# LSH-biased attention: coefficient rows fetched by bucket as bytes, a 1,792/256 split, and split value matmuls

### What is the reference?

```python
h = gelu(layernorm(frames @ W.T + b) * gamma + beta)
# attention, on the normed h; E = 256, S = 4096, NB = 64 buckets
q, v = x @ Wq.T + bq, x @ Wv.T + bv             # queries are also the keys
bits = (concat(q, 1) @ hyperplanes >= 0)        # 6 bits -> bucket of each token and head
scores = q @ q.T / sqrt(E)
same = bucket[s] == bucket[t]
attn = softmax(scores * (NB - 2 + same), axis=-1)
h = h + attn @ v
h = h + (layernorm(h) @ base_w.T + base_b + 2 * sum_e weight_e * lora_e)   # top 2 of 8 experts
```

### What does the change do?

Once a head, VectorE makes a table of factors, one row of 3,584 bytes for each of the 64 buckets, and it is stored to DRAM. GpSimd then fetches, for each tile of 128 keys, the 128 rows of its buckets with an indirect DMA, three tiles ahead; VectorE's multiplications read these bytes. The steps are now ordered half inside key tile, since one fetch serves both halves. The split of a half is 1,792 columns multiplied and 256 with two exponentials. The scores that are multiplied are written in 1,024 and 768 columns, each with one buffer, and the doubled ones have two buffers of a bank. The value matmuls take every fourth block of 32 columns, and those of a step are issued in two pairs of column tiles: tiles 0 and 1 before the second part of the scores, tiles 2 and 3 behind the masked scores. The sums are transposed by VectorE in 32x32 blocks, once a head, so the copies on ScalarE and the transposes on TensorE are gone. GpSimd's pieces of the shift rows now span all 128 partitions.

```diff
-MULT = 1536
+MULT = 1792
 EXPD = HALF - MULT
+REST = MULT - CHUNK
 BANK = 512
 ALL_HEADS = BATCH * HEADS
-STEPS = 2 * (SEQ // HALF) * TT
+HALVES = SEQ // HALF
+STEPS = 2 * HALVES * TT
 HEAD_STEPS = STEPS // 2
+TILES = STEPS // HALVES
+ROW = HALVES * MULT
...
-C_SLOTS, P_SLOTS = 3, 4
+C_SLOTS, P_SLOTS = 4, 4
+AHEAD = 3
...
+    coeff_rows = [nc.dram_tensor(f"coeff_rows{i}", (BUCKETS, ROW), UINT8).ap() for i in range(2)]
...
-        coeff = sb("coeff", [P, C_SLOTS, MULT], BF16)
+        coeff = sb("coeff", [P, C_SLOTS, ROW], UINT8)
...
-        x_pair, x_single = banks(0, 2), [banks(2, 1), banks(3, 1)]
-        x_masked, x_far, x_near = banks(4, 2), banks(4, 1), banks(5, 1)
+        x_pair = banks(0, 2)
+        x_rest = banks(2, 2)[:, 0:REST]
+        x_masked = [banks(4, 1), banks(5, 1)]
...
-        PIECES = SEQ // PIECE + 12
+        PIECES = SEQ // PIECE + 6
...
+        def place(n):
+
+            return n // HEAD_STEPS, n % HEAD_STEPS // HALVES, n % HALVES
...
+            def keep_coefficients(h, odd):
+                sp.wait_ge(coeff_made, h * HALVES + HALVES)
+                sp.dma_start(coeff_rows[odd], coeff_sb[P // 2:P, :]).then_inc(coeff_stored, 16)
...
+            def fetch_coefficients(odd, t):
+
+                pool.indirect_dma_start(coeff[:, t % C_SLOTS, :], None, coeff_rows[odd],
+                                        bass.IndirectOffsetOnAxis(row_of[odd][:, t:t + 1], 0)).then_inc(coeff_in[t % C_SLOTS], 16)
...
-                        pool.wait_ge(masked_exp, pair * STEPS + (n + 2))
+                        tile = n // HALVES + AHEAD
+                        if n % HALVES == 0:
+                            pool.wait_ge(scaled, pair * (2 * STEPS) + (2 * n + 2))
+                            if tile == TT:
+                                pool.wait_ge(row_of_ready, pair * 2 + 2)
+                                pool.wait_ge(coeff_stored, pair * 32 + 32)
+                        pool.wait_ge(masked_exp, pair * STEPS + (n + 3))
                         to = work[:, n % P_SLOTS, MULT:HALF]
                         pool.tensor_tensor(to, to, work[:, n % P_SLOTS, HALF:], ALU.add).then_inc(mixed, 1)
+                        if n % HALVES == 0:
+                            if tile < TILES:
+                                fetch_coefficients(tile // TT, tile % TT)
+                            else:
+                                with pool.If(pair < ALL_HEADS // 2 - 1):
+                                    if tile == TILES:
+                                        pool.wait_ge(row_of_ready, pair * 2 + 3)
+                                        pool.wait_ge(coeff_stored, pair * 32 + 48)
+                                        pool.tensor_tensor(ones_row[:, 0:1], ones_row[:, 0:1], ones_row[:, 0:1], ALU.mult)
+                                    fetch_coefficients(0, tile - TILES)
...
-            def copy_acc(rounds, half):
-                act.wait_ge(probs_used, rounds * TT + P_SLOTS + TT)
-                act.wait_ge(acc_turned, rounds + 1)
-                act.activation(att_sb[:, half, :], acc[half], ACT.Copy).then_inc(acc_copied, 1)
-
             with act.Fori(0, ALL_HEADS // 2) as pair:
                 for n in range(STEPS):
                     act.wait_ge(probs_used, pair * STEPS + (n + 1))
                     act.wait_ge(masked_ready, pair * STEPS + (n + 1))
-                    act.activation(work[:, n % P_SLOTS, MULT:], x_masked, ACT.Exp, scale=FAR * SCORE).then_inc(masked_exp, 1)
-                    act.wait_ge(scaled, pair * (2 * STEPS) + (2 * n + 5))
+                    act.activation(work[:, n % P_SLOTS, MULT:], x_masked[n % 2], ACT.Exp, scale=FAR * SCORE).then_inc(masked_exp, 1)
+                    act.wait_ge(scaled, pair * (2 * STEPS) + (2 * n + 4))
                     act.activation(work[:, n % P_SLOTS, 0:MULT], work[:, n % P_SLOTS, 0:MULT], ACT.Exp, scale=SCORE).then_inc(probs_ready, 1)
-                    if n == 3:
-                        with act.If(pair > 0):
-                            copy_acc(pair * 4 - 1, 1)
-                    elif n % TT == 3:
-                        copy_acc(pair * 4 + (n // TT - 1), (n // TT - 1) % 2)
-            copy_acc(2 * ALL_HEADS - 1, 1)
...
-            def scores(pair, n):
-
-                odd, half, t = n // HEAD_STEPS, n // TT % 2, n % TT
-                keys = k_op[odd][:, t * P:(t + 1) * P]
-                pe.wait_ge(scaled, pair * (2 * STEPS) + (2 * n + 2))
+            def pair_scores(pair, n):
+
+                odd, t, half = place(n)
+                pe.wait_ge(scaled, pair * (2 * STEPS) + (2 * n + 1))
                 for j in range(2):
                     q0 = half * HALF + j * BANK
-                    mm = pe.matmul(x_pair[:, j * BANK:(j + 1) * BANK], keys, q_op[odd][:, q0:q0 + BANK], start=True, stop=True)
+                    mm = pe.matmul(x_pair[:, j * BANK:(j + 1) * BANK], k_op[odd][:, t * P:(t + 1) * P], q_op[odd][:, q0:q0 + BANK], start=True, stop=True)
                 mm.then_inc(pair_ready, 1)
-                q0 = half * HALF + CHUNK
-                pe.matmul(x_single[n % 2], keys, q_op[odd][:, q0:q0 + BANK], start=True, stop=True).then_inc(single_ready, 1)
+
+            def rest_scores(pair, n):
+
+                odd, t, half = place(n)
+                pe.wait_ge(scaled, pair * (2 * STEPS) + (2 * n + 2))
+                for at, width in ((0, BANK), (BANK, REST - BANK)):
+                    q0 = half * HALF + CHUNK + at
+                    mm = pe.matmul(x_rest[:, at:at + width], k_op[odd][:, t * P:(t + 1) * P], q_op[odd][:, q0:q0 + width], start=True, stop=True)
+                mm.then_inc(rest_ready, 1)
 
             def masked_scores(pair, n):
 
-                odd, half, t = n // HEAD_STEPS, n // TT % 2, n % TT
+                odd, t, half = place(n)
                 keys = k_op[odd][:, t * P:(t + 1) * P]
                 pe.wait_ge(masked_exp, pair * STEPS + (n + 1))
-                pe.matmul(x_far, keys, q_op[odd][:, half * HALF + MULT:(half + 1) * HALF], start=True, stop=True)
-                pe.matmul(x_near, keys, q_near[odd][:, half, :], start=True, stop=True).then_inc(masked_ready, 1)
-
-            def values(pair, n):
-
-                odd, half, t = n // HEAD_STEPS, n // TT % 2, n % TT
-                if t == 0:
-                    pe.wait_ge(acc_free, pair * 4 + (n // TT + 1))
-                pe.wait_ge(probs_ready, pair * STEPS + (n + 1))
-                pe.wait_ge(mixed, pair * STEPS + (n + 1))
-                for j in range(4):
-                    mm = pe.matmul(acc[half][32 * j:32 * (j + 1), :], v_op[odd][:, t, :], work[:, n % P_SLOTS, j * BANK:(j + 1) * BANK],
+                pe.matmul(x_masked[n % 2][:, 0:EXPD], keys, q_op[odd][:, half * HALF + MULT:(half + 1) * HALF], start=True, stop=True)
+                pe.matmul(x_masked[n % 2][:, EXPD:], keys, q_near[odd][:, half, :], start=True, stop=True).then_inc(masked_ready, 1)
+
+            def values(pair, n, groups):
+
+                odd, t, half = place(n)
+                if groups[0] == 0:
+                    if t == 0:
+                        pe.wait_ge(acc_free, pair * 4 + (odd * HALVES + half + 1))
+                    pe.wait_ge(probs_ready, pair * STEPS + (n + 1))
+                    pe.wait_ge(mixed, pair * STEPS + (n + 1))
+                probs = work[:, n % P_SLOTS, 0:HALF].rearrange("p (a j r) -> p j a r", j=4, r=32)
+                for j in groups:
+                    mm = pe.matmul(acc[half][32 * j:32 * (j + 1), :], v_op[odd][:, t, :], probs[:, j, :, :],
                                    start=(t == 0), stop=(t == TT - 1), tile_position=(0, 32 * j))
-                mm.then_inc(probs_used, 1)
-
-            def turn(rounds, half):
-
-                pe.wait_ge(acc_copied, rounds + 1)
-                for i in range(4):
-                    mm = pe.transpose(acc[half][:, i * P:(i + 1) * P], att_sb[:, half, i * P:(i + 1) * P], eye_sb[:, :])
-                mm.then_inc(acc_turned, 1)
+                if groups[-1] == 3:
+                    mm.then_inc(probs_used, 1)
 
             pe.wait_ge(first_shifts, 3)
             for n in range(2):
-                scores(0, n)
+                pair_scores(0, n)
+                rest_scores(0, n)
                 masked_scores(0, n)
             with pe.Fori(0, ALL_HEADS // 2) as pair:
                 for n in range(STEPS):
                     if n + 2 == HEAD_STEPS:
                         pe.wait_ge(shift_rows, pair * (2 * PIECES) + PIECES)
                     if n + 2 < STEPS:
-                        scores(pair, n + 2)
-                        values(pair, n)
+                        pair_scores(pair, n + 2)
+                        values(pair, n, (0, 1))
+                        rest_scores(pair, n + 2)
                         masked_scores(pair, n + 2)
+                        values(pair, n, (2, 3))
                     else:
-                        if n + 2 == STEPS:
-                            with pe.If(pair < ALL_HEADS // 2 - 1):
```

(203 more changed lines are left out.)

24 lines of the change are left out of this document (8 added, 16 removed).

### What does the profiler show before the change?

One profiled execution on the slowest core, in us unless ns is written; L12 is line 12 of the kernel. 1 busy time (PEld: TensorE's weight loads), 2 busy tenths in 40 slices (PEclk: granted clock), 3 DMA queues, 4 the chain that ended last, 5 costly groups with the idle time before them and its releaser, 6 DMA issues.

```text
span 6016.2 us, 98440 instructions
## 1 busy us (share of the span) xinstructions
PE 5328.8 (89%) x28752; PEld 1461.6 (24%) x28752; DVE 5478.6 (91%) x7586; ACT 4931.4 (82%) x4323; POOL 3597.2 (60%) x3083
## 2 busy tenths in 40 slices
PE   6749989898989899898989898998999898999999
PEld 3422222222222122222222122222222222222266
DVE  6659999999999999999999999999999999999833
ACT  1119989898999899998989899999999898999811
POOL 2216666666666666666666676666666666666511
PEclk7769999999999999999999999999999999999978
DMA  2230111111111001111111111011111111110000
GB/s 73 74 89 14 21 22 21 22 21 22 21 22 21 16 7 21 22 21 22 21 22 21 22 21 22 6 17 22 21 22 21 22 21 22 21 22 1 1 25 31
DMA packets 193951, 143.36 MB, mean 24 GB/s; under 512 B 142499, under 2 KB 181500, under 8 KB 183036
## 3 DMA queue, kind: packets, MB, share of 16 engines
q1 hardware_dynamic: 193340, 136.11, 12.4%
HBM read 101.47 MB, written 34.60 MB: 23 GB/s over the span
## 4 chain that ended last, share of the span: by engine, by line
POOL 45%; issue 27%; PE 15%; DVE 8%; ACT 2%; POOLq 2%; DVEq 0%; DMA 0%; SPq 0%; ACTq 0%
POOL work L528 31%; POOL q_op L498 7%; PE psum L746 4%; DVE work L1048 4%; PE psum L725 3%; POOL q_near L508 2%; POOL q_op L511 2%; POOL q_near L506 2%; ACT work L608 2%; PE psum L735 1%; DVE coeff L1027 1%; PE psum L815 1%; PE psum L728 1%; PE psum L736 1%; PE psum L809 1%
## 5 line engine op out<-in xcount | busy, mean ns | idle before, releaser
L1048 DVE TENSOR_TENSOR work<-psum,coeff 128x1024 f32<-128x1024 f32 (+1 forms) x4096 | 3713.5, 947 | 131.2 <-PE psum L725 126.0
L528 POOL TENSOR_TENSOR work<-work 128x512 f32<-128x512 f32 x2048 | 2642.8, 1290 | 1789.4 <-ACT work L606 1595.4
L608 ACT ACTIVATE work<-work 128x1536 f32<-128x1536 f32 x2048 | 3077.5, 1503 | 176.9 <-DVE work L1048 176.6
L746 PE MATMUL psum<-work,v_op 128*32 128x512 f32 x16384 | 2224.7, 613 | 192.7 <-POOL work L528 129.4
L606 ACT ACTIVATE work<-psum 128x1024 f32<-128x1024 f32 x2048 | 2133.7, 1042 | 242.6 <-PE psum L736 202.1
L725 PE MATMUL psum<-q_op,k_op 128*128 128x512 f16 x4096 | 1266.2, 392 | 325.2 <-DVE work L1048 205.0
L1027 DVE TENSOR_SCALAR coeff<-codes,code_col 128x1536 bf16<-128x1536 bf16 x2048 | 1470.5, 719 | 23.2 <-issue 23.2
L735 PE MATMUL psum<-q_op,k_op 128*128 128x512 f16 x2048 | 805.6, 393 | 8.0 <-ACT work L606 7.3
L728 PE MATMUL psum<-q_op,k_op 128*128 128x512 f16 x2048 | 793.2, 387 | 0.0
L736 PE MATMUL psum<-q_near,k_op 128*128 128x512 f16 x2048 | 783.3, 382 | 0.0
L746 PEld LDWEIGHTS psum<-work,v_op 128*32 128x32 f32 x16384 | 361.6, 108 | 1137.9 <-ACT work L608 638.0
(11 more groups left out here) (116 smaller groups left out, 1905.4 us busy)
## 6 DMA issues: line engine op xcount, KB each, us to landing
codes<-code_rows SPq DMA_DIRECT2D x32, 1024.0 KB, 8.1
k_op<-q_parts SPq DMA_DIRECT2D x128, 128.0 KB, 5.0
q_op<-q_parts SPq DMA_DIRECT2D x128, 128.0 KB, 5.5
nu_b<-nu_rows SPq DMA_DIRECT2D x32, 512.0 KB, 12.7
v_rows<-work SPq DMA_DIRECT2D x16, 512.0 KB, 3.0
q_parts<-work SPq DMA_DIRECT2D x32, 256.0 KB, 3.2
q_near_parts<-work SPq DMA_DIRECT2D x32, 256.0 KB, 3.3
v_op<-v_rows SPq DMA_DIRECT2D x32, 256.0 KB, 11.1
```

The lines of the kernel that those rows point to most:

```text
L528: pool.tensor_tensor(to, to, work[:, n % P_SLOTS, HALF:], ALU.add).then_inc(mixed, 1)
L608: act.activation(work[:, n % P_SLOTS, 0:MULT], work[:, n % P_SLOTS, 0:MULT], ACT.Exp, scale=SCORE).then_inc(probs_ready, 1)
L746: mm = pe.matmul(acc[half][32 * j:32 * (j + 1), :], v_op[odd][:, t, :], work[:, n % P_SLOTS, j * BANK:(j + 1) * BANK], start=(t == 0), sto ...
L1048: dve.tensor_tensor(work[:, n % P_SLOTS, q0:q0 + width], tile, coeff[:, n % C_SLOTS, q0:q0 + width], ALU.mult).then_inc(scaled, 1)
```

### How long did it take before?

| what | before |
|---|---|
| time, median of 3 (lowest to highest) | 6007.96 us (6002.07 to 6010.64) |
| span of the profiled execution | 6016.2 us |
| PE, PEld | 5328.8 us (89%), 1461.6 us (24%) |
| DVE | 5478.6 us (91%) |
| ACT | 4931.4 us (82%) |
| POOL | 3597.2 us (60%) |
| chain that ended last, by engine | POOL 45%, issue 27%, PE 15%, DVE 8%, ACT 2% |
| making the factors (DVE, L1027), 2,048 times | 1470.5 us, 719 ns of one |
| adding the two exponentials (POOL, L528), 2,048 times | 2642.8 us, 1290 ns of one |
| stretch from 540 us to 5700 us: granted TensorE clock | 0.97 |

### Did it help?

Change in run time: +21.6%.

| what | before | after |
|---|---|---|
| time, median | 6009.3 us (6002.07 to 6012.05, 4 runs) | 7310.9 us (7302.35 to 7312.53, 4 runs) |
| ratio to before | 1 | 1.2165 (95% interval 1.2147 to 1.2182) |
| PE busy | 5328.8 us (89%) | 7020.9 us (96%) |
| DVE busy | 5478.6 us (91%) | 5141.0 us (70%) |
| ACT busy | 4931.4 us (82%) | 4820.3 us (66%) |

What follows compares the result with a forecast made beforehand. The prediction took TensorE to bound attention: 1.0 us of scores plus 1.9 us of values, 2.9 us a step against 2.54. The 0.36 us more over 2,048 steps is 735 us; it predicted 6720 us, range 6250 to 7000 us.

Steps and rivals of the forecast that it cites:

- four tiles side by side: Old value matmuls in attention: all four column tiles run at once, in two sets, the eight taking about 1.00 us.
- both sets of two tiles: Opposite reading of the value matmuls: pairs always ran one after the other, splitting costs nothing, about 5620 us; faster: chance 0.23.
- no other engine's work could hide it: In attention, TensorE's 2.9 us a step exceeds any other engine's, so its added time shows in full.
- the slope it named: ScalarE's exponentials in attention: (1501 - 1040)/512 ns a column, from the two old forms, giving about 1730 + 600 ns.
- the term for TensorE: TensorE in an attention step: 1.0 us of scores plus 1.9 us of values in two pairs, 2.9 us.
- The forecast's own sum: Attention: 0.36 us more a step over 2,048 steps, 735 us, with the stages before and behind unchanged.

### Why the direction was right and the time wrong

The main cause of the slowdown is the issue of the value matmuls in two pairs of column tiles with full-width scores between them. In the old kernel the eight matmuls of four tiles ran four at a time and took 1.00 us. In the changed kernel two are alive at a time, a pair takes 0.98 us, and there are two pairs a step. With all four tiles issued together again, and everything else of the change kept, the kernel took 5723.3 us instead of 7310.9. The old kernel with the split alone took 7683.2 us instead of 6000.3.

Point by point:

- The forecast read the four matmuls alive at once as four tiles side by side, and not as both sets of two tiles. On this step all hung, and it held. Windows of the changed kernel show two alive where the old one had four. The Trainium skill, "TensorEngine Tiling (Array Packing)", section "Key Properties", says that tiles operate independently and in parallel; the trace agrees, and also shows the other side: tiles that are given nothing stay idle while full-width matmuls wait behind their neighbours.
- That no other engine's work could hide it held too. TensorE is busy for 6295 of the 6360 us between 540 and 6900 us, and VectorE waits 1520 us in all for its scores.
- The forecasts for the other engines held within some 2%: multiplications with byte factors of 1224 and 957 ns (1215 and 947 forecast), exponentials of 1697 and 596 ns (1730 and 600 forecast; the slope it named gives 579 for the second), and a step of 2.39 us once TensorE is out of the way (2.35 forecast). The fetches moved 470 MB more and took GpSimd 1.0 us each, with no harm that shows: with all of the change but the split of the value matmuls, the kernel took 277 us less than the old one.
- What failed is the size of the term for TensorE. The forecast counted 1.0 us of scores and 1.9 us of values, 2.9 us a step. The timeline shows 3.15 us. A pair holds TensorE for 0.98 us, not 0.95, and 0.1 us passes ahead of each pair on the way from full-width scores into column tiles, which the sum left out altogether: 2 x 0.03 + 2 x 0.1 = 0.26 us a step, 0.25 us by the timeline. Times 2,048 steps that is some 510 us.
- The forecast's own sum, 0.36 us more a step over 2,048 steps on top of 6008 us, gives 6743 us, and it put down 6720 without saying why. Measured against the sum, 568 us are missing. The 56 us beyond the 510 fit another thing that the 2.9 us left out: the changed kernel's mean step, from the first to the last value matmul, is 3.185 us and not 3.15, since TensorE waits 74 us in all before the first scores of a step (the second and the third row below; the first is the wait for the first head). The dropped transposes go the other way, with 0.43 us of TensorE's time 64 times in the old kernel. No run takes these small terms apart.

```profile
PE psum L756 <- DVE q_op L1081: 52.0, 1, 52.0
PE psum L756 <- DVE work L1104: 50.2, 48, 8.6
PE psum L756 <- issue: 24.0, 15, 2.0
```

The row that the forecast took its 1.00 us from could not show the way in, since TensorE waited for GpSimd just there (0.25 us). But other steps of the same old trace show it, where the values were ready in time:

```profile
2630.68 0.38 PE L728 MATMUL psum<-q_op,k_op 128*128 128x512 f16 x1
2630.98 1.06 PE L746 MATMUL psum<-work,v_op 128*32 128x512 f32 x8
2631.98 0.39 PE L735 MATMUL psum<-q_op,k_op 128*128 128x512 f16 x1
2632.21 0.38 PE L736 MATMUL psum<-q_near,k_op 128*128 128x512 f16 x1
```

From a score to the values it is 0.30 us, from a score to a score 0.23 us, both behind a score of 512 columns; in about a third of the steps from 2480 to 3280 us the first is 0.30 or 0.31 us. That is the same 0.1 us. So the missing number could have been read before the change. The forecast took it as nothing, and drew its upper bound of 7000 us on that.

One more reading of the forecast does not add up. It let VectorE hold the old step with 1215 + 678 + 719 ns, which is 2.61 us in a step of 2.54 us. The records of that engine overlap a little: between 2500 and 3000 us it was busy for 486 of the 500 us. Nothing in the forecast of the slowdown rests on this.

The added visit to column tiles was seen by itself. With two places a step, but all four tiles over half of the columns in each, the kernel took 5908.9 us, 186 us more than with one place, and the added visit cost TensorE 0.25 us a step: 0.1 us to get in, and 0.15 us that does not shrink with the columns. Over 2,048 steps that is 512 us; only 186 show in the time. With one place TensorE had room for the rest: its own work is 2.07 us in a mean step of 2.39 us, in which ScalarE is busy for 95%. The Trainium skill, "TensorEngine Tiling (Array Packing)", section "Key Properties", states that a change of tiling mode drains TensorE. It gives no figure. The trace agrees as far as time passes at the change, 0.1 us on the way in; whether all of the quarter of a microsecond is such a drain, no run shows.

### What carries over to other kernels?

In these runs column tiles gave their gain only when all of them were issued together: a full-width matmul between tiles 0 and 1 and tiles 2 and 3 turned one round of 1.0 us into two. If a block of tiled matmuls has to be split so that other work gets in between, split it along the columns that stream (four tiles over half of them took 0.57 us) and not by tiles, and count about 0.25 us for each added visit; here the kernel without any split was the fastest, at 5723.3 us. Before summing up an engine's step, look for a place in the old trace where each change of mode happens without a wait, and take the time from start to start there. When a busy engine's total rises with the count and the mean of its instructions unchanged, look at how many were alive at once.

### What did the runs show of the hardware?

- The way from full-width matmuls into 32-column tiles costs 0.1 us of TensorE's time, and some 0.15 us of a visit does not shrink with its columns (0.57 us for 256 columns, 0.99 us for 512). The way in shows as a longer step between the starts of matmuls (0.21 us where two full-width ones of the same size start 0.11 us apart) and not as idle time.
- VectorE reads factors of one byte as fast as factors of two: 1224 ns for 1,024 columns out of PSUM, where it was 1215 ns. The old kernel with the split value matmuls, its factors in two bytes, has 1224 ns too, and the changed one with all eight matmuls together 1215 ns.
- An indirect fetch of 128 rows of 3,584 bytes kept GpSimd for 1.0 us and landed after 4.0 us in the median. 1,024 of them, at 117 GB/s or so in mid-attention of the kernel with the four tiles together, slowed neither those multiplications (1215 ns) nor the eight value matmuls (0.99 us, where it was 1.00 us).
